# Decoder layer, second attention: exponentials normalized before the transposes, values product added in PSUM

## The chip, the cores and the metric

One NeuronCore of one Trainium2 chip runs the kernel. The metric is the device time of one execution, in microseconds (us). Three runs of the kernel before gave 343.53, 343.77 and 343.91 us; their median, 343.77 us, is the time before. Its engines are called as in the profile: PE is TensorE (matmuls; PEld is its weight load), DVE is VectorE, ACT is ScalarE, POOL is GpSimd, SP is SyncE, which here only issues DMAs.

## The reference, cut to what matters

All inputs are float32. `x` is 32 sequences of 64 tokens of 512 features. Three residual stages follow one another.

```
x = x + attn(layernorm(x))                 # 32 heads, latent keys and values of 4 numbers
x = x + xattn(layernorm(x), ctx)           # the "second attention"
x = x + ffn(layernorm(x))                  # 512x512 weight plus a LoRA product

# xattn: pcd_up = layernorm(x), 64 channels x 512 positions per sequence; pcd_down = ctx, 64 x 128
q = Wq @ pcd_up;  k = Wk @ pcd_down;  v = Wv @ pcd_down
energy = q.T @ k / sqrt(64)                # 512 x 128 per sequence
attention = softmax(energy, axis=-1)
out = Wskip @ pcd_up + (attention @ v.T).T # 64 x 512 per sequence
```

In the second attention the 64 tokens of a sequence play the part of channels and the 512 features that of positions.

## The kernel before, in words

Tokens are handled in 16 pairs of sequences, 128 tokens (partitions) at a time. The work on a pair is cut into six phases (0: layernorm and transpose; 1: queries; 2: scores and maxima; 3: exponentials, values, output product of the first attention and x1; 4: second attention; 5: feed-forward). The kernel is a software pipeline written out by hand: step i runs phase k on pair i - k, so that up to six pairs are in work, and each engine has its own list of what it does in a step (the calls at the end of each `step`). The first 8 steps are unrolled, steps 8 to 15 are a hardware loop of two steps a turn, steps 16 to 20 are unrolled. Steps 4 to 15 hold both phase 4 and phase 0; steps 16 to 19 hold phase 4 without phase 0. Each engine runs its list in order, and semaphores named after the results order the engines among each other.

The second attention of a pair goes as follows. `p3_x1` (L819) makes x1 on DVE; POOL takes its reciprocal deviation and negated mean (`p3_rstd`, L380 to L458); ACT centers it into `x1c` (L654). `p4_gv` (L1134, L1135) makes keys and values; ACT copies them out (L633, L636), the values into `v65`, whose 65th column is 1, so that the product with it also gives the sum of the exponentials. `p4_energy` (L1149) writes the energies with positions on partitions, eight tiles of 128 x 128; DVE takes their maxima (L833), POOL scales these (L465), ACT makes eight exponentials (L644) into `ex`. PE transposes `ex` in two halves (`p4_turn`, L1160), ACT copies the result to `pt` (L661). `p4_skip` (L1172) computes skip product and residual, with positions on partitions, as four 128-column matmuls; `p4_values` (L1182) is eight matmuls with 65 columns. Every float32 matmul shows as two instructions in the profile. DVE then inverts the sums (L849), scales the product (`pvn`, L852) and adds skip and residual (L859) into `x2T`. In phase 5 PE transposes `x2T` to tokens on partitions (L1191), ACT copies that with the mean added back into `x2s` (L669), and the feed-forward product (L1198; in the last pair L1207, in two halves) reads `x2T`.

Four lists matter around the change. DVE's, in the middle of a step: p0l differences (L811), layernorm statistics of x2s (`p5_stats`, L865, L870), `p3_ctx` (L795 to L804, the normalizing of the first attention, which ends in `ctxn`), `p0_xn` (L768, the tokens of a new pair, normalized), y (L879), `rmat` (L843), x1, maxima, and `p4_x2`. PE's, from there on:

```
p3_values 1, p3_values 0, p5_ffn 3, p4_turn 0, p3_ctxT, p0_xT, p4_turn 1,
p3_out, p2_scores 1, p4_skip, p4_values | next step: p4_gv, p3_scores 1, p1_qc
```

`p3_ctxT` (L1118) waits for `ctxn`, `p0_xT` (L1012) for `xn`, `p3_out` (L1128) gives the product from which x1 is made. ACT's: the exponentials of phase 4, the two copies of ctxT (L624, L625), the copy to `pt`, xnT, then x1c, and in the next step g, v, the first large exponential (L610), the cast qcp (L573). POOL's: the chain from qcp over the splits of queries and maxima (L404 to L440), nmax (L465), half of the p0l difference (L448), x2b (L478), and small work.

## Time and profile before

| | us |
|---|---|
| median of three runs | 343.77 |
| span of the profiled execution, first to last instruction | 342.7 |
| difference between the two | 1.07 |
| busy in the span: PE, DVE, ACT, POOL | 302.4, 220.5, 184.3, 173.6 |
| busy in one steady step of 17.08 us (221.69 to 238.77): PE, DVE, ACT, POOL | 16.26, 13.28, 11.01, 10.65 |

The span is what the profile sees; the runs' median stands 1.07 us above it. The granted TensorE clock is full in all steady steps, and 0.965 as a mean over the span. PE is busy for 95% of a steady step, but its rows overlap (a matmul's end is modelled), and it does wait in two places in each step.

### The profile page before, as it was taken

To read this page: it belongs to the slowest core of one execution; us is meant where nothing else is said; L and a number is where in the kernel's file an instruction comes from. 1 tells how busy PE (TensorE), PEld (TensorE's weight loads), DVE (VectorE), ACT (ScalarE), POOL (GpSimd) and SP (SyncE) were. 2 spreads that over 40 slices of the span, in tenths; PEclk is the share of its full clock that TensorE was granted. 3 is DMA by queue.
4 is the path that set the end of the run, shared out by engine and by line. 5 is a ranking of instruction groups with operands and counts; after the bars stand their busy time and mean duration, and the time that the engine had idled before them with its cause. 6 is when DMAs were issued, how large, how long until landed. Compare 5 with 4: busy or idle time off the path is not lost.

```text
span 342.7 us, 8014 instructions
## 1 busy us (share of the span) xinstructions
PE 302.4 (88%) x2645; PEld 217.2 (63%) x2645; DVE 220.5 (64%) x404; ACT 184.3 (54%) x401; POOL 173.6 (51%) x374
## 2 busy tenths in 40 slices
PE   4597676998999999999999999999999999998876
PEld 3444453757585858585857585767576766575655
DVE  5304143568777777777777777777777767747632
ACT  3120244454847474848484848484848484757320
POOL 4303333452848383848484848484848473615212
PEclk9999699579999999999999999999999999999998
DMA  5850302111212122212121212121212111010000
GB/s 127 193 174 22 92 10 54 40 26 35 59 62 61 58 62 65 65 58 65 59 64 56 64 56 64 56 64 56 64 56 64 56 34 59 12 41 7 27 33 31
DMA packets 31404, 20.16 MB, mean 59 GB/s; under 512 B 22430, under 2 KB 24751, under 8 KB 31379
## 3 DMA queue, kind: packets, MB, share of 16 engines
q1 hardware_dynamic: 28770, 18.25, 19.6%
q10 hardware_dynamic: 2608, 1.58, 1.6%
q8 instruction: 14, 0.23, 0.3%
q14 instruction: 12, 0.09, 0.1%
HBM read 13.67 MB, written 6.16 MB: 58 GB/s over the span
## 4 chain that ended last, share of the span: by engine, by line
PE 44%; POOL 22%; issue 16%; DVE 11%; ACT 3%; DMA 2%; POOLq 1%; DVEq 0%; ACTq 0%; SPq 0%
PE wide L1182 7%; POOL p0l L448 7%; PE bank L1128 5%; PE bank L1172 4%; PE bank L1019 4%; DVE pv L795 3%; PE wide L1049 3%; PE bank L1012 3%; PE wide L1080 2%; PE bank L1118 2%; POOL mp L440 2%; POOL nmx L465 2%; POOL qcp L408 2%; DVE rden L800 2%; POOL qr L404 2%
## 5 line engine op out<-in xcount | busy, mean ns | idle before, releaser
L1198 PE MATMUL bank<-weff,x2T 128*128 128x512 f32 x120 | 60.1, 615 | 0.8 <-ACT x2s L669 0.8
L785 DVE TENSOR_REDUCE mx<-wide 128x16 f32<-128x1024 f32 x32 | 39.2, 1224 | 23.2 <-PE wide L1049 23.1
L610 ACT ACTIVATE p<-wide,lntop 128x1024 f32<-128x1024 f32 x32 | 35.7, 1115 | 11.1 <-PE wide L1080 11.1
L380 POOL TENSOR_TENSOR ve<-mv,epsc 128x1 f32<-128x1 f32 x32 | 6.1, 190 | 64.8 <-DVE mv L826 64.8
L811 DVE TENSOR_TENSOR p0l<-p,p0h 128x1024 f16<-128x1024 f32 (+1 forms) x32 | 30.6, 958 | 11.4 <-ACT p0h L617 11.4
L644 ACT ACTIVATE ex<-wide,nmx 128x128 f32<-128x128 f32 x128 | 34.7, 386 | 2.8 <-POOL nmx L465 2.8
L617 ACT CAST p0h<-p 128x1024 f16<-128x1024 f32 x32 | 33.5, 1046 | 0.1
L654 ACT ACTIVATE x1c<-x,nmean 128x512 f32<-128x512 f32 x16 | 11.6, 722 | 40.9 <-POOL nmean L458 40.9
L1182 PE MATMUL wide<-v,pt 128*128 128x65 f32 x256 | 30.4, 272 | 0.0
L1182 PEld LDWEIGHTS wide<-v,pt 128*128 128x128 f32 x256 | 29.9, 192 | 0.0
L1149 PE MATMUL wide<-g,x1c 64*128 64x128 f32 x256 | 28.7, 294 | 1.0 <-ACT g L633 0.9
L396 POOL TENSOR_TENSOR x0b<-xin,cvec 128x512 f32<-128x512 f32 x16 | 20.5, 1280 | 14.8 <-DVE cvec L740 14.8
L1149 PEld LDWEIGHTS wide<-g,x1c 64*128 64x128 f32 x256 | 25.6, 196 | 3.5 <-issue 3.3
L404 POOL TENSOR_TENSOR qr<-qc,qcp 128x132 f32<-128x132 f32 x16 | 7.0, 436 | 41.1 <-ACT qcp L573 39.1
L1198 PEld LDWEIGHTS bank<-weff,x2T 128*128 128x128 f32 x120 | 19.5, 190 | 12.6 <-issue 11.4
L1102 PEld LDWEIGHTS bank<-cbd,p0h 128*128 128x128 f16 x256 | 14.6, 96 | 19.9 <-POOL p0l L448 10.8
L1049 PEld LDWEIGHTS wide<-cst,qst 36*128 36x128 bf16 x512 | 17.3, 97 | 14.9 <-issue 12.3
L448 POOL TENSOR_TENSOR p0l<-p,p0h 128x512 f16<-128x512 f32 x16 | 24.5, 1528 | 3.4 <-ACT p0h L617 2.8
L1102 PE MATMUL bank<-cbd,p0h 128*128 128x30 bf16 x256 | 17.3, 177 | 9.8 <-POOL p0l L448 9.3
L478 POOL TENSOR_TENSOR x2b<-x2s,fbias 128x512 f32<-128x512 f32 x16 | 20.3, 1268 | 8.8 <-ACT x2s L669 8.8
L833 DVE TENSOR_REDUCE mx<-wide 128x8 f32<-128x1024 f32 x16 | 19.6, 1225 | 7.5 <-PE wide L1149 6.8
L819 DVE TENSOR_TENSOR x<-bank,x0b 128x512 f32<-128x512 f32 x16 | 11.1, 692 | 19.5 <-PE bank L1128 19.5
(151 smaller groups left out, 671.8 us busy)
## 6 DMA issues: line engine op xcount, KB each, us to landing
qst<-q_scr SPq DMA_DIRECT2D x96, 48.0 KB
out_y<-y SPq DMA_DIRECT2D x15, 256.0 KB, 2.0
xin<-in_x SPq DMA_DIRECT2D x14, 256.0 KB, 2.6
q_scr<-qpart SPq DMA_DIRECT2D x16, 96.0 KB, 2.0
wo<-in_L_attn_Wo SPq DMA_DIRECT2D x1, 1024.0 KB, 7.1
fw<-in_L_ffn_W SPq DMA_DIRECT2D x1, 1024.0 KB
cin<-in_ctx ACTq DMA_DIRECT2D x16, 64.0 KB, 1.8
xin<-in_x ACTq DMA_DIRECT2D x2, 256.0 KB, 3.0
```

Of the source, the lines that this page charges most:

```text
L396: nc.gpsimd.tensor_tensor(x0b[u][:], xin[u][:], cvec[:], ALU.add).then_inc(s["x0b"], 1)
L448: nc.gpsimd.tensor_tensor(p0l[:, cols], p0[:, cols], p0h[:, cols], ALU.subtract).then_inc(s["p0l_pool"], 1)
L610: nc.scalar.activation(p0[:, cols], W[k][:], ACT.Exp, bias=lntop[:], scale=float(LAT) ** -0.5).then_inc(s[f"e0_{k}"], 1)
L617: nc.scalar.copy(p0h[:, cols], p0[:, cols]).then_inc(s[f"p0h_{k}"], 1)
L644: fin = nc.scalar.activation(ex[:, b, c * P:(c + 1) * P], W[1][:, b * 512 + c * P:b * 512 + (c + 1) * P], ACT.Exp, bias=nmx1[:, b, c:c + 1 ...
L785: nc.vector.tensor_reduce(mx0[u][:, b, :], W[b][:].rearrange("p (h k) -> p h k", k=S), AX_X, ALU.max)\
L811: nc.vector.tensor_tensor(p0l[:, cols], p0[:, cols], p0h[:, cols], ALU.subtract).then_inc(s[f"p0l_{k}"], 1)
L1049: ins = mm(W[b][:, h * S:(h + 1) * S], qst[u][rows, h * P:(h + 1) * P], cst[u][rows, 64 * b:64 * b + 64], start=True, stop=True)
L1102: ins = mm(M[1][:, h * width:(h + 1) * width], part[:, h * P:(h + 1) * P], cbd[u][:].rearrange("p k b j -> p (k b j)"), start=(part is p0h ...
L1149: ins = mm(W[1][:, col:col + P], x1c[u][rows, c * P:(c + 1) * P], g[rows, :], start=True, stop=True)
L1182: ins = mm(W[0][:, col:col + CD + 1], pt[:, b, c * P:(c + 1) * P], v65[u][:, b, :], start=True, stop=True)
L1198: ins = mm(M[3][:, 0:D], x2T[u][:, c, :], weff[:, c], start=(c == 0), stop=(c == DC - 1))
```

## The change

ACT's eight exponentials of phase 4 also write their sums over the 128 keys, one per instruction (`accum_out` into `den1`). DVE gets a new step `p4_norm` for each half: it inverts the four sums and multiplies `ex` in place by them (one 128 x 512 tensor_tensor with both inputs in SBUF). The first call stands ahead of `p3_ctx`, the second between `p3_ctx` and `p0_xn`. The two transposes of `ex` now wait for these products (`exn_0`, `exn_1`). `v65` loses its column of ones and becomes `vx`.

On PE, `p4_skip` exchanges its operands: one matmul with 512 columns whose result has tokens on partitions. `p4_values` becomes four matmuls of 256 columns, each with 64 output partitions (one sequence of the pair), which add onto the skip product in the same PSUM bank. What was the last reciprocal, two products and one sum on DVE is now one addition of the mean (`x2s`) from PSUM. In phase 5 PE transposes `x2s` and ACT copies the result to `x2T`, for which the feed-forward product now waits, in the last pair too. Waits of other steps on `pvn`, `pv1` or `x2T` become waits on `e1`, `x2m` or `x2s`; hunks that hold only these, the list of semaphores and the removed memset are left out below.

```diff
--- before.py
+++ after.py
@@ -148,15 +148,15 @@
         x1c = two("x1c", [P, D])
         cin = two("cin", [P, CM])
         g = sb("g", [P, CM])
-        v65 = two("v65", [P, 2, CD + 1])
+        vx = two("vx", [P, 2, CD])
         mx1 = sb("mx1", [P, 2, DC])
         nmx1 = sb("nmx1", [P, 2, DC])
         ex = sb("ex", [P, 2, D])
         pt = sb("pt", [P, 2, D])
         rmat = sb("rmat", [P, P])
+        den1 = sb("den1", [P, 2, DC])
         rden1 = sb("rden1", [P, 2, DC])
-        pvn = sb("pvn", [P, DC, 2, CD])
-        x2T = two("x2T", [P, DC, P])
+        x2T = sb("x2T", [P, DC, P])
         st3 = sb("st3", [P, 6])
         mv3 = sb("mv3", [P, 2])
         ve3 = sb("ve3", [P, 1])
...
@@ -632,8 +632,8 @@
                         act.wait_ge(s["xa"], done(n, u, 1))
                     nc.scalar.activation(g[:], M[2][:, 0:CM], ACT.Copy, scale=rs2[u][:]).then_inc(s["g"], 1)
                     if has(n, u, 2):
-                        act.wait_ge(s["pv1"], done(n, u, 2))
-                    nc.scalar.copy(v65[u][:, :, 0:CD], M[2][:, CM:CM + P].rearrange("p (b c) -> p b c", b=2)).then_inc(s["v"], 1)
+                        act.wait_ge(s["x2m"], done(n, u, 2))
+                    nc.scalar.copy(vx[u][:], M[2][:, CM:CM + P].rearrange("p (b c) -> p b c", b=2)).then_inc(s["v"], 1)
 
                 def p4_exp(n, u, b):
 
@@ -642,7 +642,8 @@
                         act.wait_ge(s["pT"], done(n, u, 1))
                     for c in range(DC):
                         fin = nc.scalar.activation(ex[:, b, c * P:(c + 1) * P], W[1][:, b * 512 + c * P:b * 512 + (c + 1) * P], ACT.Exp,
-                                                   bias=nmx1[:, b, c:c + 1], scale=float(CD) ** -0.5)
+                                                   bias=nmx1[:, b, c:c + 1], scale=float(CD) ** -0.5,
+                                                   accum_out=den1[:, b, c:c + 1])
                     fin.then_inc(s[f"ex_{b}"], 1)
 
                 def p3_center(n, u):
@@ -657,16 +658,15 @@
 
                     act.wait_ge(s["pT"], done(n, u))
                     if has(n, u, 1):
-                        act.wait_ge(s["pv1"], done(n, u, 1))
+                        act.wait_ge(s["x2m"], done(n, u, 1))
                     nc.scalar.copy(pt[:].rearrange("p b n -> p (b n)"), W[0][:]).then_inc(s["e1"], 1)
 
                 def p5_x2(n, u):
 
                     act.wait_ge(s["x2"], done(n, u))
                     if has(n, u, 1):
-                        act.wait_ge(s["st3"], done(n, u, 1))
-                        act.wait_ge(s["x2b"], done(n, u, 1))
-                    nc.scalar.activation(x2s[:], M[3][:], ACT.Identity, bias=mv2[u][:, 0:1]).then_inc(s["x2s"], 1)
+                        act.wait_ge(s["ffn"], done(n, u, 1))
+                    nc.scalar.copy(x2T[:].rearrange("p c t -> p (c t)"), M[3][:]).then_inc(s["x2T"], 1)
 
                 if n[4] is not None:
                     p4_gv(n[4], r)
...
@@ -842,22 +841,23 @@
                         dve.wait_ge(s["skip"], done(n, u, 1))
                     nc.vector.scalar_tensor_tensor(rmat[:], wsbd[:], rs2[u][:], identf[:], ALU.mult, ALU.add).then_inc(s["rmat"], 1)
 
+                def p4_norm(n, u, b):
+
+                    w = ex[:, b].rearrange("p (c m) -> p c m", c=DC)
+                    dve.wait_ge(s[f"ex_{b}"], done(n, u))
+                    nc.vector.reciprocal(rden1[:, b, :], den1[:, b, :]).then_inc(s[f"rden1_{b}"], 1)
+                    dve.wait_ge(s[f"rden1_{b}"], done(n, u))
+                    nc.vector.tensor_tensor(w, w, rden1[:, b, :].unsqueeze(2).broadcast_to([P, DC, P]), ALU.mult)\
+                        .then_inc(s[f"exn_{b}"], 1)
+
                 def p4_x2(n, u):
 
-                    pv = W[0][:].rearrange("p (b m) -> p b m", b=2)[:, :, 0:DC * (CD + 1)].rearrange("p b (c k) -> p b c k", c=DC)
-                    dve.wait_ge(s["pv1"], done(n, u))
-                    nc.vector.reciprocal(rden1[:], pv[:, :, :, CD]).then_inc(s["rden1"], 1)
-                    dve.wait_ge(s["rden1"], done(n, u))
-                    for b in range(2):
-                        ins = nc.vector.tensor_tensor(pvn[:, :, b, :], pv[:, b, :, 0:CD],
-                                                      rden1[:, b, :].unsqueeze(2).broadcast_to([P, DC, CD]), ALU.mult)
-                    ins.then_inc(s["pvn"], 1)
-                    dve.wait_ge(s["pvn"], done(n, u))
-                    dve.wait_ge(s["skip"], done(n, u))
-                    if has(n, u, 2):
-                        dve.wait_ge(s["ffn"], done(n, u, 2))
-                    nc.vector.tensor_tensor(x2T[u][:].rearrange("p c t -> p (c t)"), M[1][:],
-                                            pvn[:].rearrange("p c b k -> p (c b k)"), ALU.add).then_inc(s["x2T"], 1)
+                    dve.wait_ge(s["x2m"], done(n, u))
+                    if has(n, u, 1):
+                        dve.wait_ge(s["x2"], done(n, u, 1))
+                        dve.wait_ge(s["x2b"], done(n, u, 1))
+                        dve.wait_ge(s["st3"], done(n, u, 1))
+                    nc.vector.tensor_scalar(x2s[:], M[1][:], mv2[u][:, 0:1], None, ALU.add).then_inc(s["x2s"], 1)
 
                 def p5_stats(n, u):
 
@@ -904,8 +904,12 @@
                     p3_low(n[3], 1 - r, 0)
                 if n[5] is not None:
                     p5_stats(n[5], 1 - r)
+                if n[4] is not None:
+                    p4_norm(n[4], r, 0)
                 if n[3] is not None:
                     p3_ctx(n[3], 1 - r)
+                if n[4] is not None:
+                    p4_norm(n[4], r, 1)
                 if n[0] is not None:
                     p0_xn(n[0], r)
                 if n[5] is not None and last(n[5], 1 - r):
...
@@ -1154,8 +1158,8 @@
                     if not last(n, u):
                         pe.wait_ge(s["e0_0"], done(n, u, -1))
                     else:
-                        pe.wait_ge(s["pvn"], done(n, u, 1))
-                    pe.wait_ge(s[f"ex_{b}"], done(n, u))
+                        pe.wait_ge(s["e1"], done(n, u, 1))
+                    pe.wait_ge(s[f"exn_{b}"], done(n, u))
                     for c in range(DC):
                         ins = tr(W[0][:, b * 512 + c * P:b * 512 + (c + 1) * P], ex[:, b, c * P:(c + 1) * P], identf[:])
                     if b == 1:
@@ -1166,45 +1170,44 @@
                     if not last(n, u):
                         pe.wait_ge(s["ctx_lo"], done(n, u, -1))
                     else:
-                        pe.wait_ge(s["x2T"], done(n, u, 1))
+                        pe.wait_ge(s["x2s"], done(n, u, 1))
                     pe.wait_ge(s["rmat"], done(n, u))
-                    for c in range(DC):
-                        ins = mm(M[1][:, c * P:(c + 1) * P], x1c[u][:, c * P:(c + 1) * P], rmat[:], start=True, stop=True)
-                    ins.then_inc(s["skip"], 1)
+                    mm(M[1][:], rmat[:], x1c[u][:], start=True, stop=False).then_inc(s["skip"], 1)
 
                 def p4_values(n, u):
 
                     pe.wait_ge(s["e1"], done(n, u))
                     pe.wait_ge(s["v"], done(n, u))
-                    for b in range(2):
-                        for c in range(DC):
-                            col = b * 512 + c * (CD + 1)
-                            ins = mm(W[0][:, col:col + CD + 1], pt[:, b, c * P:(c + 1) * P], v65[u][:, b, :], start=True, stop=True)
-                    ins.then_inc(s["pv1"], 1)
+                    for c in range(2):
+                        cols = slice(c * D // 2, (c + 1) * D // 2)
+                        for b in range(2):
+                            ins = mm(M[1][64 * b:64 * b + 64, cols], vx[u][:, b, :], pt[:, b, cols], start=False, stop=(c == 1))
+                    ins.then_inc(s["x2m"], 1)
 
                 def p5_x2(n, u):
 
-                    pe.wait_ge(s["x2T"], done(n, u))
+                    pe.wait_ge(s["x2s"], done(n, u))
                     if has(n, u, 1):
                         pe.wait_ge(s["y"], done(n, u, 1))
                     for c in range(DC):
-                        ins = tr(M[3][:, c * P:(c + 1) * P], x2T[u][:, c, :], identf[:])
+                        ins = tr(M[3][:, c * P:(c + 1) * P], x2s[:, c * P:(c + 1) * P], identf[:])
                     ins.then_inc(s["x2"], 1)
 
                 def p5_ffn(n, u, c):
 
                     if c == 0:
-                        pe.wait_ge(s["x2s"], done(n, u))
-                    ins = mm(M[3][:, 0:D], x2T[u][:, c, :], weff[:, c], start=(c == 0), stop=(c == DC - 1))
+                        pe.wait_ge(s["x2T"], done(n, u))
+                    ins = mm(M[3][:, 0:D], x2T[:, c, :], weff[:, c], start=(c == 0), stop=(c == DC - 1))
                     if c == DC - 1:
                         ins.then_inc(s["ffn"], 1)
 
                 def p5_ffn_halves(n, u):
 
+                    pe.wait_ge(s["x2T"], done(n, u))
                     for k in range(2):
                         cols, at = half_of(k)
                         for c in range(DC):
-                            ins = mm(W[1][:, at], x2T[u][:, c, :], weff[:, c, cols], start=(c == 0), stop=(c == DC - 1))
+                            ins = mm(W[1][:, at], x2T[:, c, :], weff[:, c, cols], start=(c == 0), stop=(c == DC - 1))
                         ins.then_inc(s["ffn_half"], 1)
 
                 if n[4] is not None:
```

## Rows read from the trace of the kernel before

**Rows 1.** Chain of waits of the whole kernel (start us, length us, engine, tile, line).
```profile
101.80 0.92 PE bank L1019 x8
...
273.29 0.92 PE bank L1019 x8
```

**Rows 2.** Chain of waits, 219 to 237 us, steady loop.
```profile
221.88 0.92 PE bank L1019 x8
222.82 0.31 DVE qc L778
...
228.66 1.67 POOL p0l L448
...
230.78 0.67 DVE pv L795
...
231.86 0.30 DVE ctxn L804
...
232.30 0.46 PE bank L1118 x8
232.75 0.59 PE bank L1012 x4
...
233.78 0.86 PE bank L1128 x2
...
235.21 1.09 PE bank L1172 x8
```

**Rows 3.** Timeline of VectorE, same stretch (start, us, line, operation; idle before in brackets).
```profile
220.98 0.21 DVE L849 RECIPROCAL rden<-wide 128x8 f32<-128x8 f32 x1 [0.52 <-PE wide L1182]
221.23 0.76 DVE L852 TENSOR_TENSOR pvn<-wide,rden 128x256 f32<-128x256 f32 x2
222.11 0.69 DVE L859 TENSOR_TENSOR x2T<-bank,pvn 128x512 f32<-128x512 f32 x1
...
226.75 1.23 DVE L811 TENSOR_TENSOR p0l<-p,p0h 128x1024 f16<-128x1024 f32 x1
...
230.04 0.18 DVE L870 BATCH_NORM_AGGREGATE mv<-st 128x2 f32<-128x6 f32 x1
...
232.07 0.54 DVE L768 TENSOR_SCALAR xn<-xin,mv,rs 128x512 f32<-128x512 f32 x1
```

**Rows 4.** Timeline of ScalarE, same stretch.
```profile
220.51 0.72 ACT L654 ACTIVATE x1c<-x,nmean 128x512 f32<-128x512 f32 x1 [2.27 <-POOL nmean L458]
221.48 0.37 ACT L633 ACTIVATE g<-bank,rs 128x128 f32<-128x128 f32 x1 [0.26 <-PE bank L1135]
...
223.15 0.30 ACT L573 CAST qcp<-qc 128x132 bf16<-128x132 f32 x1
...
228.79 2.17 ACT L644 ACTIVATE ex<-wide,nmx 128x128 f32<-128x128 f32 x8
232.81 0.26 ACT L624 COPY ctxT<-bank 64x128 f32<-64x128 f32 x1 [1.85 <-PE bank L1118]
```

**Rows 5.** Groups by line: one exponential, and ScalarE's smallest instruction.
```profile
L644 ACT ACTIVATE ex<-wide,nmx 128x128 f32<-128x128 f32 x128 | 34.7, 386 | 2.8 <-POOL nmx L465 2.8
...
L542 ACT ACTIVATE coef<-bank 128x1 f32<-128x1 f32 x1 | 0.2, 163 | 0.0
```

**Rows 6.** Timeline of GpSimd, 219 to 237 us.
```profile
226.99 1.40 POOL L382 TENSOR_TENSOR rs<-rs,mhalf 128x1 f32<-128x1 f32 x1
...
230.28 1.27 POOL L478 TENSOR_TENSOR x2b<-x2s,fbias 128x512 f32<-128x512 f32 x1
```

**Rows 7.** Groups by line: the same operation as L382 above, 32 times elsewhere.
```profile
L382 POOL TENSOR_TENSOR rs<-ve,mhalf 128x1 f32<-128x1 f32 x32 | 17.6, 550 | 2.5
```

**Rows 8.** Timeline, 91 to 92.2 us: VectorE, then GpSimd.
```profile
91.39 0.75 DVE L811 TENSOR_TENSOR p0l<-p,p0h 128x512 f16<-128x512 f32 x1 [0.65 <-ACT p0h L617]
...
91.39 0.20 POOL L465 TENSOR_TENSOR nmx<-mx,nscale 128x8 f32<-128x8 f32 x1
```

**Rows 9.** Groups by line: that difference of 512 elements, 16 times in all.
```profile
L811 DVE TENSOR_TENSOR p0l<-p,p0h 128x512 f16<-128x512 f32 x16 | 11.1, 696 | 10.0 <-ACT p0h L617 10.0
```

**Rows 10.** Chain of waits, 328 to 343 us, the end.
```profile
330.54 1.75 PE wide L1182 x16
...
333.34 0.70 DVE x2T L859
...
334.09 0.66 PE bank L1191 x4
334.74 5.16 PE wide L1207 x16
```

More of the change, by code:

```diff
@@ L180, in decoder @@
         pv5 pv0 rden0 ctxn ctxTa ctxTb ctx_lo ctx_hi
-        o x1 st2 mv2 ve2 rs2 nmean2 x1c gv g v xa mx1 nmx1 ex_0 ex_1 pT e1 rmat skip pv1 rden1 pvn x2T
-        x2 st3 mv3 ve3 rs3 x2s ffn x2b y ffn_half y_half"""
+        o x1 st2 mv2 ve2 rs2 nmean2 x1c gv g v xa mx1 nmx1 ex_0 ex_1 rden1_0 rden1_1 exn_0 exn_1 pT e1 rmat skip x2m
+        x2 x2T st3 mv3 ve3 rs3 x2s ffn x2b y ffn_half y_half"""
         s = {n: sem("s_" + n) for n in names.split()}
@@ L714, in _ @@
                 nc.vector.memset(qst[u][:], 0.0)
-                nc.vector.memset(v65[u][:], 1.0)
                 ins = nc.vector.memset(cbd[u][:], 0.0)
@@ L1039, in p2_scores @@
                     if has(n, u, 3):
-                        pe.wait_ge(s["pvn" if b == 0 else "ex_1"], done(n, u, 3))
+                        pe.wait_ge(s["e1" if b == 0 else "ex_1"], done(n, u, 3))
                     elif has(n, u, 2):
@@ L1059, in p2_maxT @@
                     if has(n, u, 3):
-                        pe.wait_ge(s["x2T"], done(n, u, 3))
+                        pe.wait_ge(s["x2s"], done(n, u, 3))
                     elif has(n, u, 2):
@@ L1075, in p3_scores @@
                     else:
-                        pe.wait_ge(s["pvn" if k == 0 else "ex_1"], done(n, u, 2))
+                        pe.wait_ge(s["e1" if k == 0 else "ex_1"], done(n, u, 2))
                     pe.wait_ge(m_in[u], nth(n, 2))
@@ L1093, in p3_values @@
                         else:
-                            pe.wait_ge(s["x2T"], done(n, u, 2))
+                            pe.wait_ge(s["x2s"], done(n, u, 2))
                         pe.wait_ge(s["cbd"], done(n, u))
```

## The prediction

> **What bounds the kernel now.** I read the chain of waits first, then each engine's timeline over one step of the steady loop. The same matmul group (the query product, L1019) stands on the chain at 101.80 and, ten steps later, at 273.29 us [rows 1]: (273.29 - 101.80) / 10 = 17.15 us per step. Steps 4 to 15 have this form, twelve of the kernel's 21, so one microsecond added to a step costs twelve.
>
> Within a step the chain is a ring through all engines [rows 2]. The query product ends at 222.80, DVE adds the bias, ACT casts at 223.15 [rows 4], and POOL's in-order list runs from there to the end of its p0l half at 228.66 + 1.67 = 230.33. PE's last value products follow, DVE's `p3_ctx` starts at 230.78 and ends in ctxn at 231.86 + 0.30 = 232.16. Then PE: ctxT 232.30, transposes of xn 232.75, output product 233.78 to 234.64, scores, skip 1.09 us, values. What the reader is to see: xn starts on DVE at 232.07 and ends at 232.61 [rows 3], 0.14 us before PE turns to it. It is hidden by almost nothing.
>
> After the output product the ring has two branches of nearly the same length. One is PE's own list through skip and values to the next query product. The other is x1, its statistics, POOL, then ACT: x1c at 220.51, g at 221.48, values, the large exponential, and the cast at 223.15. ACT stands idle for only 0.26 us on it, ahead of g [rows 4]; it can't move up by much more than that however fast PE becomes. At the join DVE is level too: its last piece of phase 4 (L859) ends at 222.11 + 0.69 = 222.80 and the bias addition starts at 222.82 [rows 2, 3].
>
> **What goes.** On PE, skip falls from 1.09 us [rows 2] to two instructions of 512 columns, which take 0.86 us in the output product [rows 2]: 0.23 gained. The values product takes 1.75 us now [rows 10]. The new one has eight instructions of 256 columns; at half of 0.43 each that is 1.72 if they run one after the other. If the two sequences' halves of the array overlap where they follow each other (each second instruction beside the next one, so five slots of 0.215 in place of eight) it is 1.08, 0.67 gained. The nearest row, L1118 with its 64 x 64 tiles, takes 0.46 us for eight [rows 2], 57 ns each; 64 columns at the output product's rate (0.43 for 512) are 54, so no overlap shows, and I take 0.03. On DVE the reciprocal, two products and sum between 220.98 and 222.80 become one instruction like L859 of 0.7 us [rows 3]: 1.1 us of DVE time goes, but only into idleness, since the bias addition still needs the query product at 222.80. So the joined branches shorten by 0.26 (PE) and 0.26 (ACT's idle time, which goes when PE's gv comes earlier): 0.25 us per step. With the overlap PE would gain 0.9, and ACT's branch would hold the gain to the same 0.26.
>
> The Trainium skill, TensorEngine Tiling (Array Packing), § Key Properties, says that different tiles load and multiply in parallel. By that rule the values product takes the 1.08 us; the sum below stays where it is, because of ACT's branch.
>
> **What comes, first half.** `p4_norm` 0 stands on DVE between L870, which ends at 230.04 + 0.18 = 230.22, and `p3_ctx`, which starts at 230.78. Its own price: a reciprocal of 0.25 from start to next start (220.98 to 221.23), and a product of 512 elements, 0.69 by L859, less the 0.08 by which independent DVE instructions overlap (two of 0.42 show as 0.76) [rows 3]: 0.86 us. Only 0.56 of it fits into the gap; from 230.22 it would end at 231.08, 0.30 late.
>
> Two waits can come before. The first is the sums. Eight exponentials take 2.17 us from 228.79 [rows 4], one lasts 0.386 [rows 5], so they start 0.255 apart and the fourth ends at 229.94. What reading out a sum costs, no row shows. Below: nothing. Above: one more smallest ACT instruction of 0.163 [rows 5] plus the lost overlap of 0.386 - 0.255 = 0.13, so 0.29 each. I take 0.19, nearer to the small instruction alone: fourth sum at 230.70, `p3_ctx` 0.8 late (at 0.29, 1.2 late).
>
> The second is POOL. Its x2b runs from 230.28 to 231.55 [rows 6], and it reads two SBUF tensors, as the new product does. POOL's L382 normally lasts 0.55 [rows 7]; at 226.99, beside DVE's L811 with two SBUF inputs (226.75 to 227.98 [rows 3]), it lasts 1.40 [rows 6] and ends 0.41 after it. So POOL waits for such a DVE instruction. The other direction has a single, small row: at 91.39 both start together and the DVE instruction lasts 0.75, where the mean of its kind is 0.696 [rows 8, 9]; POOL's was only eight elements long. Bounds for the new product, which would be ready between 230.45 and 231.35: no wait, or until 231.55. I take the wait as symmetrical, since DVE was the one delayed in the only row in which neither was already under way. Then the product runs 231.55 to 232.24 and `p3_ctx` starts at 232.16, 1.38 late, whatever the sums cost.
>
> The Trainium skill, SBUF — State Buffer, § Who interferes with whom, gives this as a lock: whoever issues first holds the shared port pair for its whole instruction, and an instruction with two SBUF inputs contends with GpSimd's reads. The trace agrees for POOL waiting (1.40 against 0.55); that DVE waits 1.1 us is shown by no row. By the rule the time is that of my forecast; without it, that of the first rival.
>
> **What comes, second half.** `p4_norm` 1 stands between ctxn and xn: another 0.86, nothing over it. Its sums are there: ACT was idle for 1.85 us before 232.81 [rows 4], and 228.79 + 2.17 + 8 x 0.19 = 232.5, against 233.7 when DVE asks. So xn ends at 232.61 + 1.38 + 0.86 = 234.85, and PE, in order, has behind that wait the transposes of xn, `p4_turn` 1, the output product and everything after: 232.75 becomes 234.89, so 2.14 late. The ACT copies of ctxT and pt are ahead of it or right behind and add nothing.
>
> **The sum.** Per full step 2.14 - 0.25 = 1.9 us; twelve steps 22.8. Steps 16 to 18 have no xn: there `p4_norm` 1 runs beside ctxT and its copies, and I count only the first half, 3 x (1.38 - 0.25) = 3.4. The end: after the values product DVE took until 334.04, transposes 0.66, then the product L1207 at once [rows 10], 332.29 to 334.74 = 2.45 us. Now 0.74 + 0.70 + a copy of 0.7 on ACT = 2.2, which gains 0.3; in step 19 the later sums and the second normalizing push `rmat` and the turn back by 0 to 0.9. I take +0.2 for all. Sum 22.8 + 3.4 + 0.2 = 26.4 on the profiled 342.7, so 369.1 of span, and with the 1.07 us by which the median stands above the span, 370.2. I say 370.
>
> **Rivals.**
> - No wait for POOL, sums at 0.19: first half 0.82 late, xn 1.68, net 1.43 a step. 17.2 + 3 x 0.57 + 0.2 = 19.1: 363. With sums at 0.29: xn 2.04 late, 1.8 a step, 368. For it: no row shows DVE held for long. Against it: the symmetry above. Chance 0.30.
> - No wait and sums for nothing: 0.30 and 1.16 late, net 0.9 a step, 10.9 + 0.2 + 0.2 = 11.3: 355. It needs two unknown costs at their lower ends. Chance 0.12.
> - More than forecast: POOL's next small instructions take their turn ahead of DVE, or the products of both halves are held. 0.3 us a step more gives 374. Chance 0.06.
> - Not slower: the normalizing is cheap and PE's gain goes through. It would take a product at xn's rate (0.54 for 512 elements [rows 3]), so 0.71 a half, no cost of the sums, the overlapped values, and ACT's branch giving way: then 0.15 + 0.71 - 0.9 = 0.0 a step, 343.8. It decides from a second half of 0.75 us downwards. For it: PE is the busiest engine. Against it: L859 and its like show 0.69 with two tensors, and ACT's branch has 0.26 to give. Chance 0.02.
>
> **How the numbers follow.** The forecast has 0.50: 370, own range 366 to 374. A range of 354 to 376 takes in both bounds of both unknown costs and leaves out the not-slower case, the tips of the cheap one and mishaps beyond the fourth. A difference of 0.2% is about what a measurement of this kernel can tell from none: faster 0.02, same 0.01, slower 0.97.
>
> **What would show it.** Chain: the query products 19.0 us apart in place of 17.15, with xn or the norm product on it. DVE: the first normalizing product lasting about 1.1 us or starting with x2b's end (forecast), or 0.69 with a start at once (rivals), the second 0.69. ACT: the eight exponentials with their sums taking 3.7 us (2.2 if free, 4.5 at the upper bound). PE: skip 0.86, values 1.7 (or 1.1), idle time of about 0.8 us right before the transposes of xn and more before ctxT. DVE idle ahead of the bias addition instead of level with it. The prediction is wrong if steps 4 to 15 are not each longer by the same amount, if the wait for xn is not where PE stands, or if the query product comes earlier than PE's and ACT's branches allow here.

## The result and the profile after

The changed kernel takes **375.88 us** (median of 4 runs, 373.40 to 377.98) against 343.84 us of the kernel before on the same chip (343.53 to 344.37): a ratio of 1.0935, 95% interval 1.0878 to 1.0993. That is 32.0 us slower, where 26.4 were forecast. The profiled execution has a span of 372.8 us, 30.1 more than before. Some executions are slower than the rest of their kernel's at a lower mean granted clock; the ratios leave them out, and since the profiles of the two kernels with reordered queues below (351.67 and 350.09 us) are of such executions, only steps at the full clock are read from those two.

The chain of waits of the kernel after: start, length, engine, tile, line, number of instructions. L1132 is the output product, L1023 the query product (L1128 and L1019 before).

```profile
163.92 0.90 PE bank L1023 x8
177.84 0.86 PE bank L1132 x2
182.41 0.92 PE bank L1023 x8
197.37 1.52 PE bank L1132 x2
202.60 0.90 PE bank L1023 x8
217.24 1.71 PE bank L1132 x2
222.72 0.92 PE bank L1023 x8
237.32 1.71 PE bank L1132 x2
242.99 0.90 PE bank L1023 x8
```

The reader is to see two kinds of steps. One is 182.41 - 163.92 = 18.49 us; the other three are 20.1 to 20.3, and in these the same output product takes 1.52 or 1.71 in place of 0.86. Over the whole steady part (86.57 to 298.62, eleven steps) the mean is 19.28, where before showed 17.15 [rows 1] and the forecast said 19.05. Two windows of this kernel, one step of each kind, and below them one of the kernel before, as long as its mean step:

```profile
163.92:182.41 18.49, 15.91 (x148) 10.00 (x147) 14.63 (x24) 11.40 (x33) 10.85 (x23) 1.00 0.20 58
222.72:242.99 20.27, 17.53 (x148) 10.87 (x147) 14.35 (x24) 11.84 (x34) 11.01 (x23) 0.92 0.17 51
```

```profile
222.00:239.15 17.15, 16.33 (x162) 12.04 (x162) 13.33 (x24) 11.08 (x26) 10.66 (x22) 1.00 0.22 60
```

Columns: window, length, busy us (instructions) of PE, PEld, DVE, ACT, POOL, granted clock, DMA share, GB/s. At the full clock PE has 0.42 us less to do than before, and yet the step is 1.34 longer: its idle time went from 0.82 to 2.58. In the longer kind the granted clock is 0.92, and PE's own busy time is 1.62 larger for the same work.

**Where PE stands idle.** The timeline of after in one of the longer steps: start, length, engine, line, operation, tiles, idle time before it. It answers to [rows 3, 4, 6] and to the middle of [rows 2].

```profile
230.24 0.37 ACT L644 ACTIVATE ex<-wide,nmx 128x128 f32<-128x128 f32 x1 [0.50 <-POOL nmx L465]
230.51 0.19 ACT L644 ACTIVATION_READ_ACCUMULATOR ex<-wide,nmx 128x1 f32 x1
230.60 0.36 ACT L644 ACTIVATE ex<-wide,nmx 128x128 f32<-128x128 f32 x1
231.28 1.26 POOL L478 TENSOR_TENSOR x2b<-x2s,fbias 128x512 f32<-128x512 f32 x1
231.99 1.10 DVE L850 TENSOR_TENSOR ex<-ex,rden 128x512 f32<-128x512 f32 x1
234.50 0.69 DVE L850 TENSOR_TENSOR ex<-ex,rden 128x512 f32<-128x512 f32 x1
234.53 0.46 PE L1122 MATMUL bank<-identf,ctxn 64*64 64x64 f32 x8 [0.66 <-DVE ctxn L803]
235.11 0.54 DVE L767 TENSOR_SCALAR xn<-xin,mv,rs 128x512 f32<-128x512 f32 x1
235.70 0.76 PE L1016 MATMUL bank<-identf,xn 128*128 128x128 f32 x4 [0.72 <-DVE xn L767]
```

Three readings. The exponentials, each with its read-out, start 0.345 apart (230.24, 230.60 and so on), where eight of them took 2.17 us before [rows 4], 0.255 apart: a sum costs 0.09 us each. The first normalizing product (L850) takes 1.10 us and is over 0.55 after POOL's x2b; the second takes 0.69. And PE idles 0.66 before ctxT and again 0.72 before the transposes of xn, which is the wait that the forecast looked for. Over the kernel the view of waits has for this last, and for the turned exponentials (us in total, number of waits, the longest):

```profile
PE bank L1016 <- DVE xn L767: 11.3, 14, 1.5
PE wide L1164 <- DVE ex L850: 8.7, 17, 0.6
```

**The granted clock.** Windows of the same step:

```profile
232.50:235.70 3.20, 1.28 (x13) 0.77 (x12) 3.10 (x8) 1.16 (x6) 1.54 (x5) 1.00 0.22 63
235.70:239.00 3.30, 3.30 (x11) 1.79 (x12) 0.87 (x2) 1.50 (x2) 0.00 (x0) 0.56 0.21 79
239.00:242.00 3.00, 3.00 (x28) 1.67 (x28) 2.75 (x5) 0.03 (x1) 0.96 (x4) 0.91 0.00 0
```

In the first, PE works 1.28 of 3.20 us, at the full clock. In the second it is busy throughout and the granted clock is 0.56, nearly all of it at the lower level, 1.2 GHz; it comes back during the third. The work in the second window is the transposes of xn, the second transposes of the exponentials and the output product, all on the ring.

**The end** (the chain, answering to [rows 10]):

```profile
363.03 1.04 PE bank L1184 x8
364.09 0.76 DVE x2s L860
...
366.23 3.73 PE wide L1210 x16
```

The values product (L1184) takes 1.04 us where the old one took 1.75. The last product takes 3.73 where it had 5.16: over it the granted clock is 1.00 in this execution, where it was 0.67 in that of before (334.74 to 339.90). No step of the forecast spoke of it.

### The profile page after: what moved, and what is told of

It reads as the page before. It is cut to its first block, busy times and chain, and to the rows that moved or that the text cites. A ratio compares the mean times of both kernels' runs of the same rounds, so it can differ in the third digit from the quotient of the medians.

```text
span 372.8 us, 7714 instructions
## 1 busy us (share of the span) xinstructions
PE 307.3 (82%) x2421; PEld 192.7 (52%) x2421; DVE 239.9 (64%) x418; ACT 192.1 (52%) x529; POOL 177.2 (48%) x374
## 4 chain that ended last, share of the span: by engine, by line
PE 46%; DVE 18%; issue 15%; ACT 11%; POOL 6%; DMA 1%; DVEq 1%; POOLq 0%; ACTq 0%; SPq 0%
DVE ex L850 6%; PE bank L1132 5%; PE wide L1153 5%; ACT ex L644 5%; PE bank L1023 4%; PE wide L1053 4%; PE bank L1175 4%; PE bank L1184 4%; PE wide L1084 3%; PE bank L1016 3%; PE wide L1164 3%; DVE pv L794 3%; ACT p0h L617 3%; DVE xn L767 2%; PE bank L1193 2%
## 5 line engine op out<-in xcount | busy, mean ns | idle before, releaser
L1200 PE MATMUL bank<-weff,x2T 128*128 128x512 f32 x120 | 61.6, 633 | 0.7 <-ACT x2T L669 0.7
L380 POOL TENSOR_TENSOR ve<-mv,epsc 128x1 f32<-128x1 f32 x32 | 12.3, 386 | 97.3 <-DVE mv L825 97.3
L644 ACT ACTIVATE ex<-wide,nmx 128x128 f32<-128x128 f32 x128 | 44.8, 379 | 2.8 <-POOL nmx L465 2.8
L610 ACT ACTIVATE p<-wide,lntop 128x1024 f32<-128x1024 f32 x32 | 35.8, 1118 | 12.7 <-PE wide L1084 12.7
L850 DVE TENSOR_TENSOR ex<-ex,rden 128x512 f32<-128x512 f32 x32 | 32.6, 1018 | 1.1
L1164 PE MATMUL wide<-identf,ex 128*128 128x128 f32 x128 | 22.6, 308 | 8.7 <-DVE ex L850 8.7
L662 ACT COPY pt<-wide 128x1024 f32<-128x1024 f32 x16 | 16.2, 1012 | 24.6 <-PE wide L1164 24.6
L1053 PEld LDWEIGHTS wide<-cst,qst 36*128 36x128 bf16 x512 | 18.4, 100 | 19.3 <-issue 17.4
L1200 PEld LDWEIGHTS bank<-weff,x2T 128*128 128x128 f32 x120 | 20.3, 197 | 15.0 <-issue 13.7
L644 ACT ACTIVATION_READ_ACCUMULATOR ex<-wide,nmx 128x1 f32 x128 | 28.1, 220 | 0.0
L1164 PEld LDWEIGHTS wide<-identf,ex 128*128 128x128 f32 x128 | 16.5, 157 | 20.7 <-issue 20.7
L1106 PE MATMUL bank<-cbd,p0h 128*128 128x30 bf16 x256 | 17.3, 177 | 10.9 <-POOL p0l L448 10.4
```

Source lines behind the costliest of these rows:

```text
L610: nc.scalar.activation(p0[:, cols], W[k][:], ACT.Exp, bias=lntop[:], scale=float(LAT) ** -0.5).then_inc(s[f"e0_{k}"], 1)
L644: fin = nc.scalar.activation(ex[:, b, c * P:(c + 1) * P], W[1][:, b * 512 + c * P:b * 512 + (c + 1) * P], ACT.Exp, bias=nmx1[:, b, c:c + 1 ...
L850: nc.vector.tensor_tensor(w, w, rden1[:, b, :].unsqueeze(2).broadcast_to([P, DC, P]), ALU.mult)\
L1053: ins = mm(W[b][:, h * S:(h + 1) * S], qst[u][rows, h * P:(h + 1) * P], cst[u][rows, 64 * b:64 * b + 64], start=True, stop=True)
L1164: ins = tr(W[0][:, b * 512 + c * P:b * 512 + (c + 1) * P], ex[:, b, c * P:(c + 1) * P], identf[:])
L1200: ins = mm(M[3][:, 0:D], x2T[:, c, :], weff[:, c], start=(c == 0), stop=(c == DC - 1))
```

## The experiments

All ratios are to the kernel before, measured on the same chip in the same job. Unless another base is named, the edit is made to the kernel after.

**The kernel after once more**, as a base.

> The changed kernel itself, as the reference for the kernels run beside it on the same chip. Theory: 376 us (ratio 1.09), twelve full steps of two kinds, 18.5 us where the granted clock stays 1.00 and about 20.2 us where it falls to 0.92 within the step; which steps fall may differ from run to run. Rival: the long steps are the same ones in each execution, at the same times, so they come from what is in them and not from the clock.

Measured: 375.21 us, ratio 1.0874 (1.0826 to 1.0923). Its chain again has output products of 0.86 us and of 1.71, in another order and with more of the long ones: the eleven steps from the output product at 102.44 on hold seven long ones, the profiled kernel after five, and the mean step is 19.59 us. So the number of long steps differs from one execution to the next, and the rival, that they are always the same ones, is out.

**Without the normalizing.** Both calls of `p4_norm` go, and the transposes wait for the exponentials instead; the output lacks the division.

```
-                if n[4] is not None:
-                    p4_norm(n[4], r, 0)      (and the one of half 1)
-                    pe.wait_ge(s[f"exn_{b}"], done(n, u))
+                    pe.wait_ge(s[f"ex_{b}"], done(n, u))
```

> The changed kernel without the normalizing on DVE: the exponentials are transposed as they are (the output lacks the division by the sums); the sums are still written by ACT, the new PE layout of skip and values stays. Theory (normalizing ahead of ctxn and of xn is the whole loss; the rest of the change gains what ACT's branch lets through): below the kernel before by 0.2 to 0.4 us per full step, 338 to 342 us, clock 1.00 throughout. Rival (the sums' read-out on ACT or the copy that the feed-forward product now waits for costs too): 345 us or more.

Measured: 334.85 us, ratio 0.9718 (0.9693 to 0.9744), better than the expected 338 to 342. A step takes 16.51 us with 15.69 of PE busy. So the rest of the change, its sums included, gains 0.64 us a step, not 0.25. `p4_norm` costs everything that is lost: 18.54 - 16.51 = 2.03 us a step at the full clock, 18.54 being the mean of the six steps of after in which the clock stays full.

**The sums alone.** The kernel before, with `accum_out` on its exponentials and the sums unused.

```
-                                                   bias=nmx1[:, b, c:c + 1], scale=float(CD) ** -0.5)
+                                                   bias=nmx1[:, b, c:c + 1], scale=float(CD) ** -0.5,
+                                                   accum_out=den1[:, b, c:c + 1])
```

> The kernel before, in which the eight exponentials also write their sums, which nobody reads. Measured in the changed kernel: exponentials 0.345 us apart in place of 0.255, so ACT is 0.7 us longer at a place where it sits idle for 1.85 us behind. Theory: hidden, 343.0 to 344.8 us, ratio 1.00 within 0.3%; the eight take 2.8 to 2.9 us. Rival: the first transposes of ex come late and push PE: 0.1 to 0.4 us per step, 345 to 349 us.

Measured: 343.72 us, ratio 1.0000 (0.9982 to 1.0018). Its exponentials, by one line:

```profile
L645 ACT ACTIVATE ex<-wide,nmx x128: 356/382/403, 74.0 to 328.1; 128x128 f32<-128x128 f32 x128
L645 ACT ACTIVATION_READ_ACCUMULATOR ex<-wide,nmx x128: 192/222/245, 74.2 to 328.4; 128x1 f32 x128
```

The read-out shows 222 ns as a row, but overlaps the next exponential, so a start comes only 0.09 later; eight of them add 0.7 us to ACT, all of it inside the 1.85 us in which ACT idled [rows 4].

**POOL's x2b moved away.** On POOL, `p5_bias` behind `p5_rstd` and `p1_values`, so that it no longer runs where the first normalizing product does.

```
-                    p5_bias(n[5], 1 - r)
-                if n[5] is not None:
                     p5_rstd(n[5], 1 - r)
                 if n[1] is not None:
                     p1_values(n[1], 1 - r)
+                if n[5] is not None:
+                    p5_bias(n[5], 1 - r)
```

> Only change against the changed kernel: POOL makes x2b (1.27 us, two SBUF inputs) behind the two small steps that follow it, so it no longer runs when DVE comes to the first normalizing product. Theory (DVE waits while POOL works through x2b): that product lasts 0.69 in place of 1.10 to 1.56 us in all steps, each full step 0.4 to 0.9 shorter, and the clock may stay up in more of them: 362 to 371 us against 375. Rival (the product is slow by itself, from its broadcast operand or from ACT writing the other half): it stays at 1.10, and the time with it.

Measured: 382.93 us, ratio 1.1153 (1.1116 to 1.1190): the time missed, on the other side. Below are the timeline of one of its steps, its line of all normalizing products (min/median/max ns), and from its chain the product ctxn one step earlier:

```profile
237.28 0.69 DVE L850 TENSOR_TENSOR ex<-ex,rden 128x512 f32<-128x512 f32 x1
238.17 1.26 POOL L478 TENSOR_TENSOR x2b<-x2s,fbias 128x512 f32<-128x512 f32 x1
238.96 0.62 DVE L803 TENSOR_TENSOR ctxn<-pv,rden 128x128 f32<-128x128 f32 x1
239.73 0.46 PE L1122 MATMUL bank<-identf,ctxn 64*64 64x64 f32 x8 [0.98 <-DVE ctxn L803]
240.31 0.54 DVE L767 TENSOR_SCALAR xn<-xin,mv,rs 128x512 f32<-128x512 f32 x1
```

```profile
L850 DVE TENSOR_TENSOR ex<-ex,rden x32: 691/691/1600, 74.7 to 368.7; 128x512 f32<-128x512 f32 x32
```

```profile
218.31 1.14 DVE ctxn L803
```

The mechanism stands: with x2b gone from beside it, the same product takes 0.69 in place of 1.10, and where x2b now runs, the small product ctxn takes 0.62 here and 1.14 in the step before, in place of 0.29 (it ends within 0.15 us of x2b). So a DVE instruction with two SBUF inputs does wait for a POOL one that is under way. The gain was handed back there nearly whole: xn starts 12.31 us after the query product (228.00 to 240.31), where it was 12.39 in after. What makes the kernel longer than after is the clock. Windows of two of its steps (columns as above):

```profile
207.97:228.00 20.03, 17.28 (x147) 10.85 (x147) 14.69 (x24) 11.76 (x34) 11.02 (x23) 0.91 0.17 52
228.00:249.73 21.73, 19.07 (x148) 11.02 (x147) 14.30 (x24) 11.79 (x33) 10.85 (x23) 0.84 0.19 51
```

All of its full steps are of about 20.0 or 21.7 us, none of 18.5. Why each of them falls to the lower clock, where in after about half did, isn't shown.

**PE kept at work.** Two products without use (128x512, written to a bank half that is overwritten afterwards) per step, one ahead of the wait for the first normalized exponentials, one ahead of the wait for xn.

```
+                    if b == 0:
+                        fill(1)
                     pe.wait_ge(s[f"exn_{b}"], done(n, u))
...
+                if n[4] is not None:
+                    fill(1)
                 if n[0] is not None:
                     p0_xT(n[0], r)
```

> The changed kernel with two more matmuls of 128 x 512 on PE, whose result is never read: one ahead of the wait for the first normalized half, one ahead of the transposes of xn, 0.86 us each at full clock, in about 0.6 and 0.7 us of idle time. Theory (the granted clock falls because PE idles in the middle of a step): the clock stays 1.00 in all full steps, each takes 18.5 to 18.8 us, five long steps lose 1.5 us each and twelve steps gain 0.1 to 0.3: 366 to 371 us, 5 to 9 below the changed kernel. Rival (the clock has nothing to do with it, PE's list is simply longer): 0 to 3 us above the changed kernel.

Measured: 368.38 us, ratio 1.0668 (1.0617 to 1.0719). One step of it:

```profile
198.09:216.69 18.60, 17.42 (x151) 10.84 (x151) 14.63 (x24) 11.40 (x33) 10.99 (x23) 1.00 0.19 56
```

PE has 1.5 us more to do than in the 18.49 step of after, at the full clock, and the steps are 18.62 in the mean (86.31 to 291.11, eleven of them), against 19.28. More work, and 6.8 us less time than the kernel after in its repeated runs: what the filled waits gave back is the clock, as the theory had it.

**The second normalizing product behind xn.**

```
-                if n[4] is not None:
-                    p4_norm(n[4], r, 1)
                 if n[0] is not None:
                     p0_xn(n[0], r)
+                if n[4] is not None:
+                    p4_norm(n[4], r, 1)
```

> Only change against the changed kernel: on DVE the second normalizing stands behind xn in place of ahead of it. Theory (the product before xn is what PE waits for at the transposes of xn): xn 0.82 us earlier (0.86 was priced, 0.82 measured between reciprocal and xn), the transposes of xn start right behind ctxT, but the second transposes of ex now wait: xn 0.46 and then 0.82 behind it, so p4_turn 1 starts about 0.4 us later than before and the output product with it, 18.5 becomes 18.9 in full-clock steps; the PE wait only changes its place. With fewer idle microseconds in one piece the clock may stay up in more steps. Range 370 to 382. Rival (it is only the wait for xn that counts): 0.8 us per step gone, 366 or less.

Measured: 361.96 us, ratio 1.0517 (1.0469 to 1.0565). The theory's figure was wrong and the rival's right. Its timeline:

```profile
242.96 0.54 DVE L767 TENSOR_SCALAR xn<-xin,mv,rs 128x512 f32<-128x512 f32 x1
243.58 0.66 PE L1016 MATMUL bank<-identf,xn 128*128 128x128 f32 x4
243.62 0.69 DVE L850 TENSOR_TENSOR ex<-ex,rden 128x512 f32<-128x512 f32 x1
244.46 0.63 PE L1164 MATMUL wide<-identf,ex 128*128 128x128 f32 x4 [0.23 <-DVE ex L850]
244.93 1.02 PE L1132 MATMUL bank<-mout,ctxT 128*128 128x512 f32 x2
```

The expectation had put the wait for the product behind the wait for xn as if they added up. They don't: the transposes of xn (0.6 us) run under the product, and 0.23 of waiting is left in place of 0.72. Steps are 18.1 to 18.3 us, all but one of them, at the full clock.

**Both of the last two together**, to see how much of that gain was the clock.

> e1_norm1_after_xn (second normalizing product behind the layer norm's product) and e2_pe_filled (two products without use per step in TensorE's waits) together: tells how much of e1's gain was the clock. If the two act on different things (path and clock), e1's steps of 18.1 to 18.3 stay and only the few steps that it still had at the low clock go: 359 to 362 us. If the fills cost TensorE time on the path once the path is shorter: 363 to 368 us.

Measured: 365.69 us, ratio 1.0643 (1.0602 to 1.0685), every step at the full clock but 18.65 long in the mean: with the shorter waits the products without use are themselves on the path. The order alone thus had nearly all of the clock's gain too. Of the 13 us between the repeated kernel after (375.2) and the one with the second product behind xn (362.0), some 7 is about what the filled kernel gave back by the clock. The rest is path: steps at the full clock are 18.18 in the mean there, where they were 18.54, so 0.36 shorter.

**The values product by sequence.** Batch half outside, column half inside, so that the array's tile changes once in it and not three times.

```
-                    for c in range(2):
-                        cols = slice(c * D // 2, (c + 1) * D // 2)
-                        for b in range(2):
+                    for b in range(2):
+                        for c in range(2):
+                            cols = slice(c * D // 2, (c + 1) * D // 2)
```

> Only change against the changed kernel: the four values matmuls in the order of the sequences, so that neighbours use the same 64 columns of the array, where before they alternate. Theory (matmuls in the two halves of the array overlap): the eight instructions take 1.5 to 1.75 us in place of 1.02, PE's list is 0.5 to 0.7 longer, of which ACT's branch hides a part: 0.2 to 0.5 us a step, 377 to 383 us, unless a busier PE holds the clock up and gives some of it back. Rival (the short time is from the 64-column weights, not from overlap): 1.02 stays and so does the time.

Measured: 377.87 us, ratio 1.1020 (1.0979 to 1.1061). The values product in it, and in after, as the timelines have them:

```profile
183.86 1.09 PE L1184 MATMUL bank<-pt,vx 128*64 128x256 f32 x8
```

```profile
180.25 1.08 PE L1184 MATMUL bank<-pt,vx 128*64 128x256 f32 x8
```

The same 1.0 to 1.1 us, and its steps at the full clock are 18.50 long, as in after. Its whole time lies in the range of the theory all the same, but the row and these steps decide for the rival: seven of eleven steps of its profile are long ones. So it isn't the change from one tile to the other at each second instruction that makes this product cheaper than my 1.72; eight instructions cost 0.127 each in either order.

**The queues in another order.** On DVE: ctx, xn, both normalizing products, rmat, x1, then y. On PE: ctxT, transposes of xn, output product, and only then the two transposes of the exponentials. On ACT the copy of xnT ahead of that of the weights.

```
DVE   -  norm 0, ctx, norm 1, xn, y, rmat, x1
      +  ctx, xn, norm 0, norm 1, rmat, x1, y
PE    -  turn 0, ctxT, xT, turn 1, out, scores, skip, values
      +  ctxT, xT, out, turn 0, turn 1, scores, skip, values
ACT   -  weights, xT
      +  xT, weights
```

> The changed kernel with other lists: DVE runs p3_ctx, xn, both normalizings, rmat, x1, and only then y; PE runs ctxT, transposes of xn, output product, and only then both transposes of ex; ACT copies xnT ahead of pt. Nothing is left out. Theory (the normalizing costs because of what is queued behind it, not by its length; the rest of the change saves 0.6 us a step as the run without normalizing showed): output product within 0.2 us of where it stands without normalizing, values 0.2 to 0.5 later, step 16.6 to 17.0 us, 335 to 342 us, below both kernels, clock 1.00 in full steps. Rival (two more products of 0.69 us on DVE and the late copy of pt make a new ring through values and x2s): 17.3 us or more, 346 us or more.

Measured: 345.98 us, ratio 1.0058 (1.0035 to 1.0081). That takes back 29 of the 31 us, but it isn't faster than before: the theory missed, and the rival's ring of 17.3 us is what came. Its steps at the full clock are 17.29 and 17.46 by turns. One of the latter, without its last 0.16 us:

```profile
172.57:189.87 17.30, 15.86 (x147) 9.94 (x146) 13.82 (x24) 11.71 (x32) 10.53 (x22) 1.00 0.21 60
```

PE idles 1.44 us in it, against 2.58 in after and 0.82 in before. Part of what is left is the wait of 0.60 ahead of ctxT, which the transposes no longer fill.

**And the context products ahead of the values product**, in that kernel and, as a control, in the kernel before.

```
+                if n[3] is not None:
+                    p4_gv(n[3], 1 - r)
                 if n[4] is not None:
                     p4_values(n[4], r)
```

> The kernel after with the queues of e7_reordered, and one more move on TensorE: the two products of the context for the next step (keys and values of the second attention, 0.55 us from their start to the start of the scores behind them) are issued ahead of the values product, not behind it. In e7 TensorE idles 0.76 us there for ScalarE's copy of the turned weights. Theory (e7 loses its gain only because TensorE's ring of out, transposes, scores, skip, wait, values, context products, query products closes at 17.30 us): the context products run in the wait, a step takes 16.75, twelve of them save 6.6, and the whole is 338 to 341 us. Rival (the ring of 17.30 closes over VectorE or ScalarE as well, which come free at the same time): 344 to 347 us.

> The same move of the context products, in the kernel before: a control. TensorE has no wait ahead of the values product there (it starts at 219.05, as the product before it ends), so the move only swaps two pieces of busy work: 343 to 346 us by both theories. Below 341 would say that a gain of e8 is not the change's.

Measured: 346.5 us, ratio 1.0057 (1.0033 to 1.0081), the same as without the move; and 346.67 us, ratio 1.0090 (1.0059 to 1.0121), for the kernel before with it, slightly above the 343 to 346 expected. In the timeline of the first of them skip, the two context products and values follow each other without a gap:

```profile
204.73 1.13 PE L1175 MATMUL bank<-x1c,rmat 128*128 128x512 f32 x2
205.69 0.38 PE L1138 MATMUL bank<-cin,kq 128*128 128x128 f32 x2
205.91 0.39 PE L1139 MATMUL bank<-wvbd,cin 128*128 128x128 f32 x2
206.23 1.08 PE L1184 MATMUL bank<-pt,vx 128*64 128x256 f32 x8
```

and so they did before the move. The idle time I had read there was that of the weight loads (PEld), which wait for ACT's copy while PE itself is still busy with skip. There was no wait to fill. The full steps did get 0.1 shorter (17.21 and 17.36 by turns), which the whole time doesn't show.

## Why the prediction came out as it did

The forecast of 370, with its range of 354 to 376, was on the right side and the measured 375.9 lies just inside, but beyond the 366 to 374 that the forecast gave its own case. That it came so near was partly luck, as the sum below shows. By its own steps:

- **The wait for xn: right.** From the query product to the output product it was 233.78 - 221.88 = 11.90 us before; now it is 177.84 - 163.92 = 13.92 at the full clock: 2.02 late, where 2.14 were forecast. PE stands idle where it was said to, before the transposes of xn.
- **DVE's wait for POOL: right.** The first product takes 1.10 (231.99 to 233.09), as the forecast's signs asked, or 1.55 where it starts earlier; with POOL's instruction gone, 0.69. The Trainium skill, SBUF — State Buffer, § Who interferes with whom, has this as a lock held for a whole instruction. The rows with x2b moved away agree: the product is short without it, and ctxn long beside it. The forecast had DVE start when x2b ends; it starts earlier, its row shows the wait inside the instruction, and it ends 0.55 after x2b, not a whole 0.69.
- **The price of a sum: too high.** 0.09 us each, not 0.19. It changed nothing, since x2b was the later of the two: in the step shown the product ends 0.55 after it, and in the next one, at the full clock, as well.
- **The join of the branches: the mis-sized term.** From the output product to the next query product it was 238.96 - 233.78 = 5.18 us; now it is 182.41 - 177.84 = 4.57. That is 0.61 gained, where 0.25 was taken; the run without normalizing says the same (0.64 a step). PE's chain has the parts, each from its start to that of the next: skip 1.05 where it had 1.08, so 0.03 gained and not the 0.23 forecast; values 1.02 where it had 1.74, so 0.72 and not 0.03; and the two context products behind them 0.64 where they had 0.50, a loss of 0.14 that the forecast did not have.

```profile
236.29 1.74 PE wide L1182 x16
```

```profile
179.27 1.05 PE bank L1175 x2
180.32 1.01 PE bank L1184 x8
```

The first line is of before, the other two of after. Why skip's two instructions take 1.05, where the output product's two take 0.86, stays open. And ACT's branch was not the stop that I made it. It shortened by 0.38, not 0.26: L610 ended 6.33 us after the output product (223.03 + 17.08 against 233.78) and now ends 5.95 after it (183.79 against 177.84). Nor was it the stop in every step of before: there already ACT is idle ahead of the cast, for DVE, in each second step of the loop. A step of before, then one of after:

```profile
171.85 0.30 ACT L573 CAST qcp<-qc 128x132 bf16<-128x132 f32 x1 [0.41 <-DVE qc L778]
```

```profile
183.96 0.30 ACT L573 CAST qcp<-qc 128x132 bf16<-128x132 f32 x1 [0.17 <-DVE qc L777]
```

The cast starts 1.27 and 1.55 us after the query product by turns, in both kernels (188.81 - 187.54 and 171.85 - 170.30 before, 165.19 - 163.92 and 183.96 - 182.41 after). So what PE gained up to the query product went through whole. The loss is 2.02 - 0.61 = 1.41 us a full step at the full clock, not 1.9. The rule from the Trainium skill, TensorEngine Tiling (Array Packing), § Key Properties, which would have given 1.08, came nearer than the row I chose (64 x 64 tiles). But the slots I had counted from it, by which the order of the tiles matters, are not what is at work: the order made no difference. What sets 0.127 us for 256 columns in a 128 x 64 tile, against 0.215 by the output product's rate, stays open.
- **The clock: missing.** I wrote that each of the steps 4 to 15 must be longer by the same amount, and named as a sign of error that they are not. They are not. In five of the eleven the new idle time of PE is followed by a stretch at the lower clock, and the step takes 1.5 to 1.7 us more than the mean of the others. No case of mine had this, though the two waits that bring it on, as the filled kernel shows, stood in the text. What decides which steps fall isn't shown. Eleven steps at the mean of the other six (18.54) would be 204.0 us in place of 212.05: the term is worth 8 us in this execution. The filled kernel, 6.8 us below the repeated one, confirms its size.

The sum then, over the profiled executions: 30.1 us = 1.9 until the first full query product (86.57 against 101.80 - 17.15 = 84.65), 23.4 in the eleven steps (212.05 - 188.65), and 4.8 behind them. Forecast were 22.8 for the twelve steps, which these show as 25.3, and 3.6 for the rest. The 4.8 hold the last product, which is 1.43 shorter by its clock in this execution than in that of before; without that the rest would have lost 6.2. Within the steps two errors of opposite sign, 0.5 us too much a step on the path and 0.7 too little by the clock, hid each other: with the join sized rightly and the clock left out, the forecast would have been about 363 (12 x 1.4 + 3 x 0.77 + 0.2 = 19.3 more than before), and further off.

Why the change is slower at all is shown from both sides: the division on DVE's queue, between PE and two things that PE waits for in order, costs 2.03 us a step at the full clock and the clock on top; everything else in the change gains 0.64. Put behind what PE waits for, the same work leaves the change 0.6% slower rather than 9%, and no order tried made it pay.

## To carry to other kernels

Work that is moved onto an engine with spare time still costs its full length where a busier engine waits, in order, for what stands behind it in the same queue: find what in that queue is needed soonest and put the new work behind it. Where a change opens new idle time on TensorE, give the granted clock a term and a chance of its own, since the work behind the gap can then run at half speed; filling the gap, or closing it by order, are both tests of that. And before a wait is put down as something to fill, read whether it is PE or only its weight loads that stand idle.

## What was not expected of the hardware

- Reading out an exponential's sum shows a row of 222 ns, and costs 0.09 us from start to start.
- A 128x512 product of DVE beside one of POOL took 1.10 to 1.56 us in place of 0.69, and ended 0.55 after it; a 128x128 one 0.62 or 1.14 in place of 0.29.
- The stretch after a gap in which PE was busy 1.28 of 3.20 us had a granted clock of 0.56, and the output product took 1.71 us in place of 0.86. The same kernel showed steps of both kinds in one execution, with xn at the same place: it starts 12.39 us after the query product in the step from 145.27 and in the one from 182.41, and the first takes 18.65 us, the second 20.19.
- The values product in 128 x 64 tiles took 1.02 us for eight instructions of 256 columns, in either order of its tiles.
